# Attention on fp32r halves, sums sent out as features by tokens, and the two score tiles of a step together between two pairs of weight tiles

## Chip, cores and metric

One core of one Trainium2 chip runs the whole program. The metric is the device time of one execution in microseconds, from the first to the last instruction with what lies around them; the time of a kernel is the median of its runs.

## The reference

Two layers, each with a feed-forward block, a mixing block and the feed-forward block again, on x of 4 sequences of 1024 tokens with 128 features. The change touches the attention of the first layer only:

```python
# 16 query heads of 8 features, 4 key/value heads, each shared by 4 query heads
q, k = rope(layernorm(x) @ w_q), rope(layernorm(x) @ w_k)
v = layernorm(x) @ w_v
scores = einsum('bhqd,bhkd->bhqk', q, k) / sqrt(8)
x = x + (softmax(scores) @ v) @ w_o
```

The other stages (token mixing with a squared relu and a sigmoid gate, a mixture of 8 experts with the best 2 chosen and a shared one, a linear recurrence) stay as they are.

## The kernel before

The program is a row of stages, each a block in which the five engines run their own instruction lists and wait for each other by semaphores: load, token mixing, `project_stage`, `attention_stage`, `attention_out_stage`, token mixing, the experts, the recurrence, the experts, the output. Between two stages all engines meet.

`project_stage` goes over 8 chunks of 512 tokens. It turns the normalized tokens, multiplies them with the weights of queries, keys and values, rotates queries and keys, and splits each into three bf16 parts (`PARTS = 3`): the number, what is left of it, and what is left of that. The parts go to memory (`query_parts`, `key_parts`).

`attention_stage` goes over 16 units (`U`), a unit being one sequence and one key head with its four query heads. `Units.load` brings a unit's parts in so that each of the 3 x 3 products of parts has its own rows: 72 rows (`SPLIT`) for 8 features. A unit is worked on in two passes. Pass 1 (`pass1`, L724) puts queries as weights against the keys: a tile of 128 queries by 1024 keys in one of two double banks `s1_ps`, of which VectorE takes the maximum of each row (`take_maximum`, L816). Per unit these are 32 tiles, 16 in each half (512 queries for each of four heads). The maxima are transposed on TensorE (`turn_maxima`, L732), negated and split in two bf16 parts on VectorE, and sent by SyncE as two more rows under the queries (`put_maxima`, rows 72 and 73, against which the keys have ones), so that pass 2 gives scores less their maxima. Pass 2 (`scores`, L740) puts 128 keys as weights against 512 queries in one of two banks `st_ps`; ScalarE takes the exponential (L890) into `weights`, and `values` (L750) multiplies four of these with the values of the key tile, one head in each 32 columns of the array, into the bank `pv_ps`. The values have a column of ones, so that the sums of the weights come out with them. At the end of a half VectorE copies the sums (L842), TensorE transposes them (`turn_sums`, L761), and VectorE divides them (L848, L851) into `k.attended`.

The order of TensorE's work is written out in `half_unit`: a half-unit has 8 steps (`kt`), and a step has two scores of this unit, the values of the step before, two more scores, and two tiles of pass 1 of the next unit, of two matmuls each. At `kt == 1` the sums of the last half are turned, at `kt == 3` the maxima of the next. So pass 1 of one unit runs beside pass 2 of the one before; the first unit's pass 1 runs alone, and the last unit's pass 2 too, there with four score banks (`score_bank`).

SyncE's queue holds, per unit, the loads of the unit after next for pass 1 and of the next for pass 2 (12 transfers), and the maxima's rows. `attention_out_stage` gathers `k.attended` by tokens on ScalarE (L916), turns it (L225), copies it (L922), multiplies with the output weights (L938), adds to x (L947) and takes the statistics for the next norm (L218).

Of the kernel before, what the change touches and what calls it, by code (L numbers as in the profile page):

```python
# [10 lines left out]
F32 = mybir.dt.float32  # L11
# [114 lines left out]
def recycle_stage(k):  # L126


    nc = k.nc
    numbers = sorted(sem.num for sem in k.used)  # L130
    with nc.Block() as block:
        @block.sync
        def _(sp):
            sp.sem_clear(range(numbers[0], numbers[-1] + 1))
    assert numbers == list(range(numbers[0], numbers[-1] + 1)), numbers
    for sem in k.used:
        nc.release_semaphore(sem)
    k.used.clear()
# [215 lines left out]
PARTS = 3  # L354
SPLIT = PARTS * PARTS * HD
AUG = SPLIT + 2
VW = 32
# [18 lines left out]
class Units:  # L376

    LOADS = 2 * PARTS
# [3 lines left out]
    def __init__(self, k, ctx, qd, kd):  # L382
        self.qd, self.kd = qd, kd
        self.q_parts = [k.sb(f"q_parts{c}", [P, PARTS, CH], BF16, ctx) for c in range(self.BUFFERS)]
        self.k_parts = k.sb("k_parts", [P, PARTS, CH], BF16, ctx)
# [9 lines left out]
    def load(self, sp, q, kk, sem, u):  # L395

        unit_q, unit_k = self.qd[ds(u, 1), :, :, :, :, :], self.kd[ds(u, 1), :, :, :]
        for a in range(PARTS):
            rows = slice(a * HD * PARTS, (a + 1) * HD * PARTS)
            sp.dma_start(kk[rows, :], unit_k.rearrange("u d i t -> (u d i) t")).then_inc(sem, 16)  # L400

            sp.dma_start(q[rows, :, :, :], unit_q[:, :, a, :, :, :].rearrange("u d (b h) r t -> (u d) b (h r t)", b=1)
                         .to_broadcast([HD, PARTS, G * T])).then_inc(sem, 16)
# [16 lines left out]
    def load1(self, sp, u, j):  # L420
        self.load(sp, self.q1[j], self.k1[j], self.q1_in[j], u)

    def load2(self, sp, u, j):
        self.load(sp, self.q2[j], self.k2[j], self.q2_in[j], u)


def project_stage(k, w, units):
# [7 lines left out]
    s = {n: k.sem(n) for n in ("xn_ready turned xt_ready q_ready q_turned q_rotated q_split1 q_rest q_split2 q_split3 "  # L435
                               "k_ready k_turned k_rotated k_split1 k_rest k_split2 k_split3 v_ready v_copied v_filled "
                               "tables_in ones_set").split()}
# [6 lines left out]
    tables_k = nc.inline_tensor(np.ascontiguousarray(table_k), name="rope_tables_k").ap()  # L444
    with ExitStack() as ctx:
        def pair(name):
            return [k.sb(f"{name}{c}", [P, CH], ctx=ctx) for c in range(2)]

        xn = [k.sb(f"xn{c}", [P, TC, D], ctx=ctx) for c in range(2)]
        xt = [k.sb(f"xt{c}", [P, CH], ctx=ctx) for c in range(XT)]  # L450
        q_cos, q_sin, rot, rest = (pair(n) for n in ("q_cos", "q_sin", "rot", "rest"))
        cos, sin = k.sb("cos", [P, T], ctx=ctx), k.sb("sin", [P, T], ctx=ctx)
        cos_k, sin_k, k_cos, k_sin, k_rot, k_rest = (k.sb(n, [P, CH], ctx=ctx) for n in
                                                     "cos_k sin_k k_cos k_sin k_rot k_rest".split())
# [8 lines left out]
        def _(sp):  # L463
            start(sp, [*units.q1_in, *units.q2_in])
            for dst, src in ((cos, tables[0]), (sin, tables[1]), (cos_k, tables_k[0]), (sin_k, tables_k[1])):
                sp.dma_start(dst[:, :], src).then_inc(s["tables_in"], 16)
            for n in range(QUAD):
                sp.wait_ge(s["q_split3"], n + 1)
                units.store_queries(sp, n)
            sp.wait_ge(s["k_split3"], 1)  # L470
# [5 lines left out]
            sp.wait_ge(s["ones_set"], 2)  # L476
# [3 lines left out]
        def _(pool):  # L480
            for n in range(CHUNKS + 1):
                c = n % 2
                if n < CHUNKS:
                    pool.wait_ge(s["q_turned"], n + 1)
                    wait_if(pool, s["q_rest"], n - 1)
# [6 lines left out]
                if n == 1:  # L492

                    pool.wait_ge(s["q_rotated"], 2)
                    for j, k2 in enumerate(units.k2):
                        pool.memset(k2[64:AUG, :], 1.0).then_inc(s["ones_set"], 1)
                        pool.wait_ge(s["ones_set"], j + 1)
                if n > 0:
                    c, parts = (n - 1) % 2, q_parts[(n - 1) % QB]
                    pool.wait_ge(s["q_split2"], n)  # L500
                    pool.tensor_tensor(parts[:, 2, :], rest[c][:, :], parts[:, 1, :], ALU.subtract)\
                        .then_inc(s["q_split3"], 1)

        @block.vector
        def _(dve):
# [12 lines left out]
            for n in range(CHUNKS + 1):  # L518
# [6 lines left out]
                if n > 0:  # L525

                    c = (n - 1) % 2
                    dve.wait_ge(s["q_split1"], n)
                    wait_if(dve, s["q_split3"], n - 2)
                    dve.tensor_tensor(rest[c][:, :], rot[c][:, :], q_parts[(n - 1) % QB][:, 0, :], ALU.subtract)\  # L530
                       .then_inc(s["q_rest"], 1)
# [8 lines left out]
                if n > 0 and n % QUAD == 0:  # L540
                    dve.wait_ge(s["k_split1"], n // QUAD)
                    wait_if(dve, s["k_split3"], n // QUAD - 1)
                    dve.tensor_tensor(k_rest[:, :], k_rot[:, :], k_parts[:, 0, :], ALU.subtract).then_inc(s["k_rest"], 1)
                    dve.wait_ge(s["k_split2"], n // QUAD)
# [1117 lines left out]
```

## Time and profile before

| | before |
|---|---|
| median of 3 runs | 1635.24 us (1632.47 to 1635.45) |
| the profiled execution | 1635.16 us |
| its span | 1633.4 us |
| granted clock of TensorE, mean | 0.917 |
| TensorE busy | 1413.8 us, 87% |
| VectorE busy | 1085.0 us, 66% |
| ScalarE busy | 893.8 us, 55% |
| GpSimd busy | 342.3 us, 21% |
| moved by DMA | 85.33 MB, 52 GB/s over the span |

Attention, from the first pass-1 matmul to the last division, lies from 118 to 903 us of the span. The busy times are those in which an engine has at least one instruction in flight; register work and waits don't count. A granted clock of 1.00 is 2.4 GHz, of 0.50 it is 1.2 GHz.

### The profile page before, as it was taken

How to read it: one execution, taken by the hardware profiler on the slowest of the kernel's cores; microseconds unless marked ns; L12 is line 12 of the kernel's file. 1: busy time of each engine (PE TensorE's matmuls, PEld its weight loads, DVE VectorE, ACT ScalarE, POOL GpSimd, SP SyncE). 2: the span in 40 equal slices, each digit the busy share in tenths (PEclk: the TensorE clock that was granted, in tenths of full speed). 3: DMA queues.
4: the chain of work that ended last, by engine and by line, in shares of the span. 5: the costliest groups of instructions: out<-in, count | busy, mean ns of one | idle time of the engine just before them, and what ended most of it. 6: DMA issues, size and time to landing. Idle time of an engine off the chain costs nothing. (4 is left out here: it accounts for less than half of the span.)

```text
span 1633.4 us, 28910 instructions
## 1 busy us (share of the span) xinstructions
PE 1413.8 (87%) x8120; PEld 759.1 (46%) x8121; DVE 1085.0 (66%) x1904; ACT 893.8 (55%) x1989; POOL 342.3 (21%) x343
## 2 busy tenths in 40 slices
PE   4778999999999999999999677949996587769991
PEld 3431333333333333333332465639995374469991
DVE  4879788888888888888883485415553765235552
ACT  5430677777777777777778653315453532135550
POOL 2240000000000000000000012754443205734444
PEclk9885999999999999999999786979998678979996
DMA  7623011111001111110100000122221201122215
GB/s 229 254 77 94 19 38 38 37 36 36 16 21 36 37 37 37 36 30 14 30 19 1 1 1 17 53 58 62 59 61 48 76 1 40 53 62 60 60 52 158
DMA packets 65985, 85.33 MB, mean 52 GB/s; under 512 B 13794, under 2 KB 54120, under 8 KB 63232
## 3 DMA queue, kind: packets, MB, share of 16 engines
q1 hardware_dynamic: 57216, 67.59, 14.2%
q0 software_dynamic: 8704, 16.93, 3.1%
q8 instruction: 34, 0.56, 0.1%
q14 instruction: 31, 0.25, 0.1%
HBM read 51.68 MB, written 33.57 MB: 52 GB/s over the span
## 5 line engine op out<-in xcount | busy, mean ns | idle before, releaser
L816 DVE TENSOR_REDUCE attend_maxima<-attend_s 128x1 f32<-128x1024 f32 x512 | 603.1, 1220 | 100.1 <-PE attend_s L724 99.1
L890 ACT ACTIVATE attend_weights<-attend_st 128x512 f32<-128x512 f32 x992 | 538.4, 594 | 227.7 <-PE attend_st L740 227.7
L740 PE MATMUL attend_st<-mix_q,mix_k 74*128 74x512 bf16 x992 | 309.8, 387 | 0.3 <-ACT attend_weights L890 0.3
L724 PE MATMUL attend_s<-mix_k,mix_q 72*128 72x512 bf16 x1024 | 281.5, 396 | 12.8 <-SPq L63 7.9
L750 PE MATMUL attend_pv<-attend_weights,attend_v 128*32 128x512 f32 x2048 | 274.5, 608 | 0.6 <-ACT attend_weights L890 0.6
L740 PEld LDWEIGHTS attend_st<-mix_q,mix_k 74*128 74x128 bf16 x992 | 77.5, 97 | 311.1 <-ACT attend_weights L890 280.2
L1362 POOL DMA_INDIRECT results<-moe_y,moe_index x144 | 141.5, 983 | 186.4 <-DVE moe_y L1178 180.2
L724 PEld LDWEIGHTS attend_s<-mix_k,mix_q 72*128 72x128 bf16 x1024 | 98.1, 99 | 154.6 <-DVE attend_maxima L816 31.7
L1161 DVE TENSOR_TENSOR moe_hidden<-moe_silu,moe_up 128x352 f32<-128x352 f32 x144 | 75.1, 521 | 124.8 <-ACT moe_silu L1329 117.0
L705 POOL COPY attend_v<-mix_values 128x256 f32 (+1 forms) x16 | 6.4, 400 | 699.7 <-PE attend_pv L750 697.4
L1329 ACT ACTIVATE moe_silu<-moe_gate 128x352 f32<-128x352 f32 x144 | 66.8, 464 | 149.9 <-PE moe_up L1262 149.9
L1285 PE MATMUL moe_down<-w_down,moe_ht 128*128 (+1 forms) x864 | 121.0, 276 | 0.1
L1285 PEld LDWEIGHTS moe_down<-w_down,moe_ht 128*128 128x128 f32 (+1 forms) x864 | 107.7, 191 | 1.4 <-issue 0.7
L1303 ACT ACTIVATE moe_sh_silu<-moe_gate 128x512 f32<-128x512 f32 (+1 forms) x48 | 28.4, 596 | 103.9 <-PE moe_up L1199 103.9
L1168 DVE TENSOR_TENSOR moe_xt_lower<-moe_turn,moe_xt_upper 128x128 fp32r<-128x128 f32 x144 | 42.0, 292 | 64.4 <-ACT moe_xt_upper L1341 58.1
L1354 POOL DMA_INDIRECT slots<-recur_moe_rows,recur_moe_slot x64 | 61.3, 958 | 98.3 <-DVE recur_moe_slot L1134 79.1
L1071 DVE TENSOR_TENSOR moe_sh_hidden<-moe_sh_silu,moe_up 128x512 f32<-128x512 f32 (+1 forms) x48 | 32.7, 685 | 70.3 <-ACT moe_sh_silu L1303 70.3
L1354 POOL DMA_INDIRECT slots<-mix_moe_rows,mix_moe_slot x64 | 63.5, 991 | 70.7 <-DVE mix_moe_slot L1134 51.5
L1279 PE MATMUL moe_turn<-ident,moe_rows 128*128 128x128 f32 x144 | 40.4, 280 | 43.2 <-DMA moe_rows<-slots 41.6
L1273 PE MATMUL moe_ht<-ident,moe_hidden 128*128 128x128 f32 (+1 forms) x432 | 71.5, 274 | 2.8 <-issue 2.0
L750 PEld LDWEIGHTS attend_pv<-attend_weights,attend_v 128*32 128x32 f32 x2048 | 40.4, 108 | 68.6 <-issue 67.1
L1341 ACT ACTIVATE moe_xt_upper<-moe_turn 128x128 fp32r<-128x128 f32 x144 | 40.4, 280 | 51.2 <-PE moe_turn L1279 51.2
(219 smaller groups left out, 1931.7 us busy)
## 6 DMA issues: line engine op xcount, KB each, us to landing
mix_q<-query_parts SPq DMA_DIRECT2D x96, 192.0 KB
slots<-filler SPq DMA_DIRECT2D x16, 585.0 KB, 15.9
moe_rows<-slots SPq DMA_DIRECT2D x144, 65.0 KB, 1.8
mix_k<-key_parts SPq DMA_DIRECT2D x96, 48.0 KB
recur_both<-results SPq DMA_DIRECT2D x4, 1024.0 KB, 9.6
output_both<-results SPq DMA_DIRECT2D x4, 1024.0 KB, 9.6
query_parts<-mix_q_parts SPq DMA_DIRECT2D x24, 128.0 KB, 2.3
results<-moe_y,moe_index POOLq DMA_INDIRECT x144
```

What stands on the lines that cost most here:

```text
L724: last = pe.matmul(s1_ps[m % 2][:, j * CH:(j + 1) * CH], q1[n % 2][:, half, r, t * P:(t + 1) * P], k1[n % 2][:, j * CH:(j + 1) * CH], star ...
L740: pe.matmul(bank, k2[n % 2][:, kt * P:(kt + 1) * P], q2[n % 2][:, half, r, :], start=True, stop=True).then_inc(s["st_full"], 1)
L750: last = pe.matmul(pv_ps[r * 32:(r + 1) * 32, :], v2[n % 2][:, kt, :], weights[kt % 2][:, r, :], start=(kt == 0), stop=(kt == KT - 1))
L816: dve.reduce_max(maxima[n % 2][:, half, m % G, m // G:m // G + 1], s1_ps[m % 2][:, :], AX.X)\
L890: act.activation(weights[kt % 2][:, r, :], score_bank(i, n, m * 4 + r)[0], ACT.Exp, scale=SCALE)\
L1161: dve.tensor_tensor(hidden[j % 2][:, :], silu[j % 2][:, :], up_ps[j % 2][:, 0:F], ALU.mult)\
L1168: dve.tensor_tensor(xt_lower[q][:, :], turn_ps[:, 0:P], xt_upper[q][:, :].bitcast(F32), ALU.subtract)\
L1273: last = pe.transpose(ex_ht_ps[0:width, h, :], hidden[(j - 1) % 2][:, first:first + width], k.ident[:, :])
L1285: last = pe.matmul(down_ps[j % 2][:, 0:D], ht[j % 2][0:width, h, :], w["down"][0:width, ds(e, 1), h, :].rearrange("p a f -> p (a f)"), sta ...
L1329: act.activation(silu[j % 2][:, :], gate_ps[j % 2][:, 0:F], ACT.Silu).then_inc(x["ex_silu_done"], 1)
L1354: pool.indirect_dma_start(slots[:, :], bass.IndirectOffsetOnAxis(m["slot"][c][:, n:n + 1], 0), m["rows"][c][:, n, :], None).then_inc(scatt ...
L1362: pool.indirect_dma_start(results[:, :], bass.IndirectOffsetOnAxis(index[j][:, :], 0), y[j][:, :], None, bounds_check=B * T * CHOICES - 1, ...
```

## The change

Queries and keys are split into two fp32r halves instead of three bf16 thirds, so the 2 x 2 products of parts take 32 rows (`SPLIT`) and with the two rows of the maxima 34 (`AUG`). They are kept twice in the tiles, from row 0 and from row 64 (`SIDE`): for pass 1 the two 512 halves of the keys lie at the two sides, for pass 2 the odd and the even heads. Two matmuls that stand together then use separate rows of the array, each into a bank of its own. In pass 1 the two additional rows are zeros, read from memory. Each part has twice the bytes; a unit's loads are 8 (pass 1) and 12 transfers (pass 2).

```diff
-PARTS = 3
+PARTS = 2
 SPLIT = PARTS * PARTS * HD
 AUG = SPLIT + 2
+SIDE = 64
+PAIRS = G // 2
+ROWS = SIDE + AUG
...
-        self.q1 = [k.sb(f"q1{j}", [SPLIT, 2, G, CH], BF16, ctx) for j in range(2)]
-        self.k1 = [k.sb(f"k1{j}", [SPLIT, T], BF16, ctx) for j in range(2)]
-        self.q2 = [k.sb(f"q2{j}", [AUG, 2, G, CH], BF16, ctx) for j in range(2)]
-        self.k2 = [k.sb(f"k2{j}", [AUG, T], BF16, ctx) for j in range(2)]
+        self.q1 = [k.sb(f"q1{j}", [ROWS, 2, G, CH], F32R, ctx) for j in range(2)]
+        self.k1 = [k.sb(f"k1{j}", [ROWS, CH], F32R, ctx) for j in range(2)]
+        self.q2 = [k.sb(f"q2{j}", [ROWS, 2, G // PAIRS, CH], F32R, ctx) for j in range(2)]
+        self.k2 = [k.sb(f"k2{j}", [ROWS, T], F32R, ctx) for j in range(2)]
```

In `project_stage` the second remainder and the third part fall away for queries and for keys. The order on TensorE becomes: scores 0 and 1, both pass-1 tiles, scores 2 and 3, the values of the step before. There are three score banks everywhere; the bank of the small transposes is gone.

```diff
+            def fill(n, half, m, into):
+                t, r = m // G, m % G
+                for side in range(2):
+                    rows = slice(side * SIDE, side * SIDE + AUG)
+                    last = pe.matmul(into[:, side * CH:(side + 1) * CH],
+                                     q1[n % 2][rows, half, head(r), t * P:(t + 1) * P],
+                                     k1[n % 2][rows, :], start=True, stop=True)
+                last.then_inc(s["s1_full"], 1)
...
             def scores(i, n, half, kt, r):
+                m = kt * 4 + r
+                rows, g = place(r)
+                back = (1, 0, 2)[m] if m < BANKS else BANKS - m - 1
+                after(pe, s["exp_done"], unit(i, n) * 64 + half * 32 - back)
+                pe.matmul(st_ps[m % BANKS][:, :], k2[n % 2][rows, kt * P:(kt + 1) * P],
+                          q2[n % 2][rows, half, g, :], start=True, stop=True).then_inc(s["st_full"], 1)
...
                 for kt in range(KT):
                     scores(i, n, half, kt, 0)
                     scores(i, n, half, kt, 1)
+                    between(i, n, half, kt, 0)
+                    between(i, n, half, kt, 1)
+                    scores(i, n, half, kt, 2)
+                    if kt == 1 and exists(*following(i, n, half)[:2]):
+                        turn_maxima(*following(i, n, half))
+                    scores(i, n, half, kt, 3)
                     if kt:
                         values(i, n, half, kt - 1)
```

The maxima are negated and split by VectorE at the start of a half, before they are transposed (`minus`, 128 x 32); the transpose goes to the corner of `pv_ps` (`maxima_ps`), so it waits until ScalarE has copied the sums of the last half out of that bank, and the first values of the half wait until ScalarE has copied the maxima out.

```diff
+            def turn_maxima(i, n, half):
+                h = unit(i, n) * 2 + half
+                pe.wait_ge(s["m_split"], nth(h + 1))
+                after(pe, s["m_copied"], h)
+                after(pe, s["o_copied"], h - 1)
+                pe.transpose(maxima_ps, minus[:, :, :].rearrange("p a m -> p (a m)"), k.ident[:, :])\
+                  .then_inc(s["m_turned"], 1)
...
                     for r in range(G):
                         act.wait_ge(s["st_full"], nth(u * 64 + m * 4 + r + 1))
+                        act.activation(weights[kt % 2][:, r, :], st_ps[(kt * 4 + r) % BANKS][:, :], ACT.Exp, scale=SCALE)\
                            .then_inc(s["exp_done"], 1)
+                        if kt == 1 and r == 0 and exists(*following(i, n, half)[:2]):
+                            copy_maxima(*following(i, n, half))
+                    if kt == 0 and before:
+                        copy_sums(i, *before)
```

The sums are no longer transposed and divided: SyncE sends them to memory as they stand, features by tokens (`Attended.send`, four transfers per half), and they are read back with a row per feature (`Attended.load`) together with the sums of the weights. These are inverted on VectorE (a reciprocal of 512 elements in a row), spread over the 128 features by a matmul with a table of ones (`widen`), multiplied in (`normalize`), projected (`project`) and added. Six of the eight chunks (`EARLY`) are done so beside the last unit's pass 2, a `widen` or a `project` between scores 1 and 2 of twelve steps; the last two follow in `attention_out_stage`, which has nothing else left.

```diff
+            def between(i, n, half, kt, tile):
+                step = half * KT + kt
+                if exists(i, n + 1):
+                    pass1(i, n + 1, half, 2 * kt + tile)
+                elif tile == 1 and 1 <= step <= 2 * attended.EARLY:
+                    if step % 2:
+                        widen(step // 2)
+                    else:
+                        project(step // 2 - 1)
```

## Rows read from the trace of the kernel before

**Rows 1.** The page: busy time, share of the span, instructions of each engine.
```profile
PE 1413.8 (87%) x8120; PEld 759.1 (46%) x8121; DVE 1085.0 (66%) x1904; ACT 893.8 (55%) x1989; POOL 342.3 (21%) x343
```

**Rows 2.** The page, costliest groups: out<-in xcount | busy, mean ns | idle before.
```profile
L816 DVE TENSOR_REDUCE attend_maxima<-attend_s 128x1 f32<-128x1024 f32 x512 | 603.1, 1220 | 100.1 <-PE attend_s L724 99.1
...
L890 ACT ACTIVATE attend_weights<-attend_st 128x512 f32<-128x512 f32 x992 | 538.4, 594 | 227.7 <-PE attend_st L740 227.7
...
L750 PE MATMUL attend_pv<-attend_weights,attend_v 128*32 128x512 f32 x2048 | 274.5, 608 | 0.6 <-ACT attend_weights L890 0.6
```

**Rows 3.** Timeline, TensorE, one step: start us, us, engine, line, op, xcount.
```profile
397.12 0.60 PE L740 MATMUL attend_st<-mix_q,mix_k 74*128 74x512 bf16 x2
397.56 1.03 PE L724 MATMUL attend_s<-mix_k,mix_q 72*128 72x512 bf16 x4
398.43 0.65 PE L740 MATMUL attend_st<-mix_q,mix_k 74*128 74x512 bf16 x2
399.01 1.06 PE L750 MATMUL attend_pv<-attend_weights,attend_v 128*32 128x512 f32 x8
400.00 0.60 PE L740 MATMUL attend_st<-mix_q,mix_k 74*128 74x512 bf16 x2
```

**Rows 4.** Timeline, TensorE: the maxima's transposes of two half-units in turn.
```profile
263.48 0.28 PE L732 MATMUL attend_small<-ident,attend_maxima 128*16 128x128 f32 x1
...
287.00 0.28 PE L732 MATMUL attend_small<-ident,attend_maxima 128*16 128x128 f32 x1
```

**Rows 5.** Timeline, last unit, without pass 1 beside it.
```profile
868.49 1.08 ACT L890 ACTIVATE attend_weights<-attend_s 128x512 f32<-128x512 f32 x2 [1.04 <-PE attend_s L740]
...
869.13 0.10 PEld L740 LDWEIGHTS attend_s<-mix_q,mix_k 74*128 74x128 bf16 x1 [0.53 <-ACT attend_weights L890]
...
876.10 0.10 PEld L740 LDWEIGHTS attend_s<-mix_q,mix_k 74*128 74x128 bf16 x1 [0.31 <-ACT attend_weights L890]
...
876.43 0.16 PEld L750 LDWEIGHTS attend_pv<-attend_weights,attend_v 128*32 128x32 f32 x8 [0.23 <-issue]
...
877.42 0.11 PEld L740 LDWEIGHTS attend_st<-mix_q,mix_k 74*128 74x128 bf16 x2 [0.84 <-ACT attend_weights L890]
...
877.91 1.08 ACT L890 ACTIVATE attend_weights<-attend_st 128x512 f32<-128x512 f32 x2
```

**Rows 6.** Timeline, TensorE, routed experts: fp32r matmuls of 352 columns.
```profile
1122.92 0.42 PE L1258 MATMUL moe_gate<-mix_upper_gate,moe_xt_upper 128*128 x1
...
1123.18 0.32 PE L1259 MATMUL moe_gate<-w_gate,moe_xt_upper 128*128 x1
...
1123.34 0.33 PE L1258 MATMUL moe_up<-mix_upper_up,moe_xt_upper 128*128 x1
```

**Rows 7.** Windows: us, busy PE, PEld, DVE, ACT, POOL; clock, DMA, GB/s.
```profile
130.00:135.00 5.00, 4.43 (x10) 0.52 (x8) 5.00 (x5) 0.00 (x0) 0.00 (x0) 0.50 0.80 258
...
175.00:180.00 5.00, 5.00 (x30) 1.43 (x29) 4.92 (x6) 3.71 (x7) 0.00 (x0) 1.00 0.02 3
...
950.00:960.00 10.00, 8.17 (x53) 6.29 (x52) 9.86 (x22) 6.95 (x15) 2.07 (x2) 1.00 0.01 2
```

**Rows 8.** Timeline: attention's first exponentials, its last values, the output stage's end.
```profile
156.35 1.09 ACT L890 ACTIVATE attend_weights<-attend_st 128x512 f32<-128x512 f32 x2 [37.94 <-PE attend_st L740]
...
900.17 1.07 PE L750 MATMUL attend_pv<-attend_weights,attend_v 128*32 128x512 f32 x8 [0.57 <-ACT attend_weights L890]
...
919.68 0.88 DVE L218 BATCH_NORM_STATS2 stats<-x 128x6 f32<-128x128 f32 x4
```

**Rows 9.** Timeline, VectorE: reciprocals of 16 and of 32 elements.
```profile
902.75 0.26 DVE L848 RECIPROCAL attend_den<-attend_small 128x16 f32<-128x16 f32 x1 [0.75 <-PE attend_small L761]
...
921.98 0.35 DVE L114 RECIPROCAL rstd<-root 128x32 f32<-128x32 f32 x1 [0.39 <-ACT root L108]
```

**Rows 10.** Timeline, VectorE: the last split of the keys in projection.
```profile
116.16 0.69 DVE L545 TENSOR_TENSOR mix_k_parts<-project_k_rest,mix_k_parts 128x512 bf16<-128x512 f32 x1 [0.70 <-ACT mix_k_parts L598]
```

**Rows 11.** The page, DMA issues: op xcount, KB each, us to landing.
```profile
query_parts<-mix_q_parts SPq DMA_DIRECT2D x24, 128.0 KB, 2.3
```

More of the change, by code:

```diff
@@ L129, in recycle_stage @@
     nc = k.nc
-    numbers = sorted(sem.num for sem in k.used)
+    runs = []
+    for number in sorted(sem.num for sem in k.used):
+        if runs and number == runs[-1][-1] + 1:
+            runs[-1].append(number)
+        else:
+            runs.append([number])
     with nc.Block() as block:
@@ L133, in _ @@
         def _(sp):
-            sp.sem_clear(range(numbers[0], numbers[-1] + 1))
-    assert numbers == list(range(numbers[0], numbers[-1] + 1)), numbers
+            for run in runs:
+                sp.sem_clear(range(run[0], run[-1] + 1))
     for sem in k.used:
@@ L690, in _ @@
                 sp.wait_ge(sem, count)
+            attended.load_spread(k, sp, spread_in)
             put_maxima(0, 0, 0)
[L692 to L696 removed]
+            run(sp, half_unit)
+            sp.wait_ge(s["o_copied"], nth(2 * U))
+            attended.send(sp, o_sb[1], U - 1, 1, o_out[1])
+            for j in range(2):
+                sp.wait_ge(o_out[j], nth(SENT * U))
         @block.gpsimd
@@ L715, in _ @@
         def _(pe):
-            def pass1(i, n, half, m):
-                step = half * 16 + m
-                if not (isinstance(i, int) and unit(i, n) == 0 and step < 2):
-                    after(pe, s["s1_max"], unit(i, n) * 32 + step - 1)
-                t, r = m // G, m % G
-                for j in range(2):
-                    last = pe.matmul(s1_ps[m % 2][:, j * CH:(j + 1) * CH], q1[n % 2][:, half, r, t * P:(t + 1) * P],
-                                     k1[n % 2][:, j * CH:(j + 1) * CH], start=True, stop=True)
-                last.then_inc(s["s1_full"], 1)
@@ L728, in turn_maxima @@
-            def turn_maxima(i, n, half, scaled):
-                pe.wait_ge(s["s1_max"], nth(unit(i, n) * 32 + (half + 1) * 16))
-                after(pe, s["o_scaled"], scaled)
-                pe.transpose(small_flat[0:G * HT, 0:P], maxima[n % 2][:, half, :, :].rearrange("p g t -> p (g t)"),
-                             k.ident[:, :]).then_inc(s["m_turned"], 1)
-            def scores(i, n, half, kt, r):
-                m = half * 32 + kt * 4 + r
-                bank, ahead = score_bank(i, n, m)
-                after(pe, s["exp_done"], unit(i, n) * 64 + m + 1 - ahead)
-                pe.matmul(bank, k2[n % 2][:, kt * P:(kt + 1) * P],
-                          q2[n % 2][:, half, r, :], start=True, stop=True).then_inc(s["st_full"], 1)
+            def fill(n, half, m, into):
+                t, r = m // G, m % G
+                for side in range(2):
+                    rows = slice(side * SIDE, side * SIDE + AUG)
[3 more added lines that the diff above has]
+                last.then_inc(s["s1_full"], 1)
```

450 lines of the change are left out of this document (241 added, 209 removed).

## The prediction

> **What bounds the kernel now.** I read the profile from the coarse to the fine. The busy line of the page puts TensorE first, with 1413.8 us of 1633.4, ahead of VectorE and ScalarE [rows 1]; that is a mean over stages, so it only says where to begin. The costliest groups then show that four lines of attention hold the most work: the maximum over a score tile, the exponential, the score matmuls and the sums of values [rows 2]. Attention is 16 units of two half-units, each of 8 steps. The timeline of one step shows what ends last: from one pair of score matmuls to the same pair of the next step it is 400.00 - 397.12 = 2.88 us, and TensorE has matmuls in flight all of it: a score pair 0.44, four pass-1 matmuls 0.87, a score pair 0.58 with what lies before the values, and the values 0.99 [rows 3]. In the same 2.88 us VectorE needs two maxima of 603.1/512 = 1.18, 2.36 in all [rows 2], and ScalarE four exponentials. A pair of these ends 1.08 after its start and one takes 0.59, so they follow each other 0.49 apart: 1.96 a step [rows 2, 5]. TensorE therefore sets the step. The transposes of the maxima, one per half-unit, stand 23.52 us apart [rows 4], that is eight steps and 0.48 for the two groups of transposes. Thirty such half-units make 705.6 of the 1633.4 us.
>
> **The score products.** The bf16 thirds have 72 or 74 rows and fill the array from top to bottom; the fp32r halves have 34 rows and stand at rows 0 and 64, so two of them can run side by side. The first question is what fp32r costs. In the routed experts three fp32r matmuls of 352 columns begin at 1122.92, 1123.18 and 1123.34: 0.16 apart in the stream, and 0.26 for the first, whose weights had to be loaded first [rows 6]. 352 columns at 2.4 GHz are 0.147, so an fp32r matmul costs one column per cycle and 0.016 more; scaled by columns, 512 take 0.22 to 0.24 against 0.215 for bf16 (half of 0.44) [rows 3, 6]. The weight load that nothing hides is 0.26 - 0.16 = 0.10, no more than with bf16, where one score matmul and its load are 0.33 [rows 5].
> The second question is whether two of them overlap. The trace of before has no matmuls in separate rows. Its nearest row is that of the values, which stand in separate columns: 8 matmuls of 0.61 each are through in 1.06 [rows 2, 3], where one after another at 0.43 would take over 3. So matmuls in separate parts of the array overlap fully in that form. I take full overlap also for rows, because both matmuls of a pair write separate banks and neither waits for the other. Then the eight score matmuls of a step cost four times 0.23, and TensorE has 4 x 0.23 + 0.99 + 0.14 (the second change between wide and narrow tiles, 0.58 - 0.44) = 2.05 us of work per step instead of 2.88. The other end of the bound is no overlap: 8 x 0.235 + 1.13 = 3.01.
> The Trainium skill ("TensorEngine Tiling (Array Packing)", Key Properties) says that different tiles load and multiply in parallel, but that a change of tiling mode drains the engine. The trace agrees with the second half in its 0.13 to 0.14 on either side of the values [rows 3, 5]. By the first half alone one would expect 2.05 us a step, which the other engines don't allow.
>
> **What is late next.** Not TensorE's sum, but a chain between TensorE and ScalarE. With three score banks the fourth score of a step waits for the first exponential of the same step, and the values stand behind that score in TensorE's queue, with the first score of the next step behind them. I add it up from the last unit, which already runs without pass 1: from the load of the fourth score to the values 876.43 - 876.10 = 0.33; from the values to the next first score 877.42 - 876.43 = 0.99; from there to its exponential 877.91 - 877.42 = 0.49; the exponential 0.594; and 0.05 until the load it releases (868.49 + 0.59 to 869.13) [rows 2, 5]. That is 2.45, and with 0.02 to 0.03 more for each of the two fp32r matmuls in it 2.50 us. VectorE's two maxima (2.36) and ScalarE's four exponentials (1.96) lie inside it. VectorE could still be the end at 2.41 with its two small operations per half-unit, and a delay where the two chains meet could give 2.65: these are the bounds of the step. I take 2.51.
> Per half-unit comes what stands at its border. ScalarE now copies the sums (0.6, the price of an exponential of that size) and the maxima (up to 0.3), 0.9 in all. Of its 8 x (2.51 - 1.96) = 4.4 us of slack this takes a fifth, but it stands at one place: the copy of the sums waits for the last values, the transpose of the maxima waits for that copy since both use the bank of the sums, and in TensorE's queue the fourth score, the values and the next step wait behind that transpose. I price this at 0.3 (bounds 0 and the whole 0.9). A half-unit is then 8 x 2.51 + 0.3 = 20.4 us, and thirty of them give 30 x (23.52 - 20.4) = **94 us less**. VectorE needs 16 x 1.18 + 0.45 = 19.3 of the 20.4 and is hidden; if the chain were shorter, 19.3 would be the end.
> SyncE issues 20 loads per unit instead of 12 and four small ones per maxima instead of two; at under 1 us each they lie inside 41 us. The sums that are sent out, four transfers a half-unit, have two buffers and land in about the 2.3 us of the parts [rows 11]. Nothing on the path waits for them before the end. Removed beside the path are VectorE's copy, reciprocal and scaling and TensorE's five transposes.
>
> **The first unit's maxima alone.** This stretch is VectorE's: 5.00 busy of 5.00, at 1.2 GHz (clock 0.50) [rows 7]. Its 32 maxima cost the same. The main loop begins cold as well: from the first exponential to that of the last unit it is 868.49 - 156.35 = 712.1 us for 705.6 of half-units, 6.5 for the slow start [rows 5, 8]; with fewer columns to stream I take 2 off (bounds +5 and -4).
>
> **Projection.** Five operations per chunk of queries become three, but TensorE sets that pace. Of the last keys the second split and the third fall away from the path: 0.69 and the 0.70 of waiting ahead of it [rows 10]. That is 2 us less, or nothing if the loads of doubled bytes take it.
>
> **The last unit and the output.** Without pass 1 a step is now ScalarE's 1.96: from 868.49 to 900.17 there are sixteen [rows 5, 8]. With three banks instead of four the chain above holds here too, 2.50, so 16 x 0.53 = 8.5 us more. Twelve of the steps get a widening or a projection, 0.86 us of fp32 columns (two passes of 0.43) and a change of mode, between the second and the third score; 0.33 + 0.86 + 0.26 = 1.45 against the 0.49 + 0.594 + 0.05 = 1.13 that the fourth score waits anyway: about 0.4 each, 5 us. A first wait for the inversion costs 1: a reciprocal is 0.26 for 16 and 0.35 for 32 elements in a row, 5.6 ns an element, so some 3 us for 512 [rows 9]. Sum: **14 more** (bounds 8 and 20). In return the output stage shrinks from eight chunks to two: now it lasts from the last sums at 903 [rows 9] to the last statistics at 920.6 [rows 8], then a transfer out and one in (2.3 each and their issue), an inversion of 3, and two chunks of some 3 each partly at the low clock. With the longer tail behind the last values I get **1 less** (bounds -5 and +5).
>
> **The sum.** -94 - 2 - 2 + 14 - 1 = -85. The profiled execution took 1635.16 us, 0.08 under the median of 1635.24, so the sum made on it holds for the median: **1550 us**, 0.948 of before. With the step at 2.41 it is 1525; with the step at 2.65 and a border of 0.9 it is 30 x 1.7 = 52 more, 1602.
>
> **Rivals.**
> No overlap of rows (slower): if the second matmul of a pair waits for the first, whether by its own weight load or since fp32r allows no split, TensorE's work is 3.01 a step, and with a border of 0.5 a half-unit is 24.6. That is 1.1 more than now: +32 in the loop and +9 around it, **1676**. The point from which it decides is a pair of 0.43: a half-unit of 23.22 just pays for the 9 around the loop, which is (23.22 - 0.5)/8 = 2.84 a step, and without the 1.13 of the values and the changes four times 0.43. For it speaks that no row shows it working, against it the values' columns. Chance 0.14.
> Half overlap: weight loads of 0.10 to 0.19 each [rows 6] pace the pairs at 0.33. The stretch between the values and the fourth score grows to 4 x 0.33, the step to 2.65 to 2.7, a half-unit to 21.8: 52 less in the loop and 9 more around it, **1592**. Chance 0.12. The Trainium skill ("TensorE: Matmul & The Clock Gate", Part 3) gives a speedup of 3.07 for four row tiles; scaled to two that is an estimated 1.5 times, a pair of about 0.31, which would be this rival. No run here has shown it.
> The clock falls (mostly slower): today TensorE streams in the loop without a gap and its clock is 1.00. After the change it pauses in every step: 0.92 + 0.86 of 2.51 are columns. In the first unit's pass it also pauses at every tile and the clock stays at 0.50; in the token mix it is in flight 8.17 of 10 us and keeps 1.00 [rows 7]. A loop that held the low clock would have 4 x 0.45 + 2.0 = 3.8 a step, +0.9 x 240 = +216: 1850. It would then be full, and a full engine got its clock back at the loop's start, so a mixed 1600 to 1700 is likelier. Chance 0.08.
> VectorE ends last: a step of 2.41, **1525**. Chance 0.14, beside the forecast.
> That the sums' way out does nothing is no case of its own: it is the +13 of the ends.
>
> **How the numbers follow.** Forecast (the chain, 1535 to 1580) 0.52; VectorE 0.14; half overlap 0.12; no overlap 0.14; clock 0.08. All but the last two are faster by more than 0.2% (3.3 us, about what a measurement of this kernel can tell from no change), and a third of the clock's cases too: 0.80 faster, 0.02 within, 0.18 slower. Held at 1520 and 1640 the range leaves out no overlap and most of the clock's cases, 0.20 together.
>
> **What would show it.** Right: transposes of maxima about 20.4 us apart; pairs of score matmuls of which both start within 0.1 us; ScalarE idle about 0.5 a step waiting for the first score; TensorE's weight loads waiting for exponentials; VectorE near 0.94 busy; last unit about 46 us; clock 1.00. Wrong: starts of a pair 0.23 apart (no overlap), the step's gaps all waiting for VectorE (its rival), a clock below 1 in the loop. The forecast fails most easily in the chain's 2.50, as each 0.1 there is worth 24 us.

## The result, and the profile after

The changed kernel takes **1942.47 us** (median of 4 runs, 1941.52 to 1944.87) against 1635.01 for the kernel before: 1.1887 times as long (95% interval 1.1866 to 1.1907), where 1550 was forecast and 1640 was the end of the range. The profiled execution took 1944.87, its span is 1942.7, and TensorE's mean granted clock in it is 0.668 instead of 0.917.

The page of the changed kernel, with the busy line, the clock's line of the 40 slices, and the costliest groups, answers to [rows 1, 2]:

```profile
PE 1709.0 (88%) x7976; PEld 939.1 (48%) x7977; DVE 1058.2 (54%) x1809; ACT 902.7 (46%) x2003; POOL 339.2 (17%) x343
...
PEclk9865555555555555555555558779799967889996
...
L914 DVE TENSOR_REDUCE attend_maxima<-attend_s 128x1 f32<-128x1024 f32 x512 | 601.9, 1220 | 424.5 <-PE attend_s L808 424.5
L979 ACT ACTIVATE attend_weights<-attend_st 128x512 f32<-128x512 f32 x1024 | 553.8, 592 | 423.6 <-PE attend_st L833 419.7
L845 PE MATMUL attend_pv<-attend_weights,attend_v 128*32 128x512 f32 x2048 | 485.0, 1041 | 0.0
```

VectorE and ScalarE do the same work in the same times as before, and each now waits some 420 us for TensorE, where the maximum waited 99 and the exponential 228 [rows 2]. The matmuls of the values, which the change doesn't touch, take 1041 ns instead of 608 [rows 2]. So the loss isn't in what was changed, but in the engine's speed. The windows (us; busy PE, PEld, DVE, ACT, POOL; clock, DMA share, GB/s) of the changed kernel say since when, and answer to [rows 7]:

```profile
150.00:650.00 500.00, 499.33 (x1925) 198.35 (x1929) 289.51 (x273) 270.37 (x509) 2.80 (x7) 0.50 0.13 33
650.00:1150.00 500.00, 500.00 (x1935) 198.32 (x1927) 286.97 (x270) 270.44 (x509) 2.80 (x7) 0.50 0.12 31
...
1165.00:1170.00 5.00, 5.00 (x23) 1.56 (x26) 2.25 (x6) 2.46 (x5) 0.00 (x0) 0.77 0.00 0
1170.00:1200.00 30.00, 29.50 (x178) 11.81 (x171) 10.57 (x29) 22.83 (x43) 0.00 (x0) 1.00 0.02 4
1200.00:1205.00 5.00, 4.17 (x16) 1.04 (x16) 0.00 (x0) 2.73 (x6) 0.00 (x0) 0.64 0.00 0
```

The clock stands at 0.50, 1.2 GHz, for a thousand microseconds in which TensorE has a matmul in flight all the time. It rises in the last unit, right after the first projection of the output (fp32 over 128 rows, from 1163.48) has stood among the score matmuls, and falls again between 1200 and 1205, the last projection being through at 1196.

One step on the timeline of the changed kernel (start us, us, engine, line, op, xcount; in brackets the idle time before and what ended it), against [rows 3]:

```profile
501.37 0.79 PE L833 MATMUL attend_st<-mix_q,mix_k 34*128 34x512 f32 x2
...
501.96 1.05 PE L808 MATMUL attend_s<-mix_k,mix_q 34*128 34x512 f32 x4
502.20 1.08 ACT L979 ACTIVATE attend_weights<-attend_st 128x512 f32<-128x512 f32 x2 [1.70 <-PE attend_st L833]
...
502.82 0.82 PE L833 MATMUL attend_st<-mix_q,mix_k 34*128 34x512 f32 x2
502.85 0.29 PEld L833 LDWEIGHTS attend_st<-mix_q,mix_k 34*128 34x128 f32 x1
...
503.57 1.93 PE L845 MATMUL attend_pv<-attend_weights,attend_v 128*32 128x512 f32 x8
...
505.44 0.79 PE L833 MATMUL attend_st<-mix_q,mix_k 34*128 34x512 f32 x2
```

The step is 505.44 - 501.37 = 4.07 us, not 2.88. The four pass-1 matmuls take 502.82 - 501.96 = 0.86, and 512 columns at 1.2 GHz alone are 0.43: two run at a time, the rows do overlap. What ends the step is the forecast's chain with TensorE's links at the low clock: from the load of the fourth score to the values 503.57 - 502.85 = 0.72, the values to the next first score 505.44 - 503.57 = 1.87, to its exponential 502.20 - 501.37 = 0.83, the exponential 0.59, and 0.06 until the load that it releases. The maxima's transposes stand 33.38 apart, where [rows 4] had 23.52:

```profile
490.33 0.39 PE L824 MATMUL attend_pv<-ident,attend_minus 128*32 128x128 f32 x1
...
523.71 0.39 PE L824 MATMUL attend_pv<-ident,attend_minus 128*32 128x128 f32 x1
```

The stretches add up to the whole. Two moments of the changed kernel, the last unit's first exponential and the load for the last values:

```profile
1153.16 2.08 ACT L979 ACTIVATE attend_weights<-attend_st 128x512 f32<-128x512 f32 x4 [1.82 <-PE attend_st L833]
...
1207.42 0.20 PEld L845 LDWEIGHTS attend_pv<-attend_weights,attend_v 128*32 128x32 f32 x4 [0.66 <-issue]
```

The first exponential starts at 151.33 instead of 156.35, 5.0 earlier. From there to the last unit's first exponential (at 1153.16) it is 1001.8 instead of 712.1, +289.7. From that to the start of the last values (1207.42) 54.3 instead of 31.7, +22.6. From there to the last statistics (1228.92) 21.5 instead of 19.5, +2.0 [rows 5, 8]. That is +309.3, and the spans differ by 309.3. The loop is the loss.

### The profile page after: what moved, and what is told of

Its sections match the earlier page's. It is cut to its first block and busy times, and to the rows that moved or that the text cites. A ratio compares the mean times of both kernels' runs of the same rounds, so it can differ in the third digit from the quotient of the medians.

```text
span 1942.7 us, 29314 instructions
## 1 busy us (share of the span) xinstructions
PE 1709.0 (88%) x7976; PEld 939.1 (48%) x7977; DVE 1058.2 (54%) x1809; ACT 902.7 (46%) x2003; POOL 339.2 (17%) x343
## 5 line engine op out<-in xcount | busy, mean ns | idle before, releaser
L979 ACT ACTIVATE attend_weights<-attend_st 128x512 f32<-128x512 f32 x1024 | 553.8, 592 | 423.6 <-PE attend_st L833 419.7
L845 PE MATMUL attend_pv<-attend_weights,attend_v 128*32 128x512 f32 x2048 | 485.0, 1041 | 0.0
L833 PEld LDWEIGHTS attend_st<-mix_q,mix_k 34*128 34x128 f32 x1024 | 223.9, 290 | 482.0 <-ACT attend_weights L979 395.1
L833 PE MATMUL attend_st<-mix_q,mix_k 34*128 34x512 f32 x1024 | 427.7, 738 | 1.9 <-ACT attend_weights L979 1.9
L808 PE MATMUL attend_s<-mix_k,mix_q 34*128 34x512 f32 x1024 | 278.8, 636 | 16.5 <-DVE attend_maxima L914 11.1
L808 PEld LDWEIGHTS attend_s<-mix_k,mix_q 34*128 34x128 f32 x1024 | 168.3, 327 | 56.6 <-DVE attend_maxima L914 27.7
L845 PEld LDWEIGHTS attend_pv<-attend_weights,attend_v 128*32 128x32 f32 x2048 | 51.0, 138 | 110.6 <-ACT attend_weights L979 95.7
```

The source lines that it names most:

```text
L808: last = pe.matmul(into[:, side * CH:(side + 1) * CH], q1[n % 2][rows, half, head(r), t * P:(t + 1) * P], k1[n % 2][rows, :], start=True, ...
L833: pe.matmul(st_ps[m % BANKS][:, :], k2[n % 2][rows, kt * P:(kt + 1) * P], q2[n % 2][rows, half, g, :], start=True, stop=True).then_inc(s[" ...
L845: last = pe.matmul(pv_ps[head(r) * 32:(head(r) + 1) * 32, :], v2[n % 2][:, kt, :], weights[kt % 2][:, r, :], start=(kt == 0), stop=(kt == ...
L979: act.activation(weights[kt % 2][:, r, :], st_ps[(kt * 4 + r) % BANKS][:, :], ACT.Exp, scale=SCALE)\
```

## The experiments

Two theories stood at the start. **Pauses** (A): the change leaves TensorE waits in each step, and these keep the clock down. **Rows** (B): matmuls that fill few rows of the array don't bring the clock up, however closely they follow. A third, **the start** (C): the loop would hold a high clock, if it had it once. All experiments are edits of the changed kernel, but for the one that edits the kernel before. Those without an interval are one run each.

### A warm start

```diff
                     fill(0, half, m, s1_ps[m % 2])
+            for _ in range(20):
+                pe.matmul(st_ps[2][:, :], k.ident[:, :], <512 columns of x>, start=True, stop=True)
```

> The changed kernel with 20 fp32 matmuls of 128 x 128 by 512 columns on TensorE between the first unit's pass 1 and the loop, so that the loop begins at the high clock. Theory A (the pauses of TensorE in each step lose the clock, in whatever rows its columns stream): the clock is 1.00 at the loop's start, falls to 0.50 within some 10 to 20 us, steps go back to 4.07 us, and the whole is 1942 plus some 10 for the burst. Theory C (only the cold start is at fault, a warm loop would hold the clock): steps of 2.5 us at clock 1.00 throughout, about 1570 us. Theory B (packed rows count for less) expects what A expects here.

Measured: 1961.61 us. The windows of the run with the burst (columns as above):

```profile
155.00:169.00 14.00, 14.00 (x34) 6.06 (x32) 0.00 (x0) 0.00 (x0) 0.00 (x0) 1.00 0.00 0
170.00:175.00 5.00, 4.68 (x21) 1.44 (x18) 4.62 (x4) 3.92 (x9) 0.00 (x0) 0.89 0.02 4
175.00:180.00 5.00, 5.00 (x22) 1.87 (x20) 2.36 (x2) 2.26 (x5) 0.00 (x0) 0.50 0.19 41
```

The burst of full-height fp32 matmuls brings the clock to 1.00, the loop starts with it at 169, and loses it at about 174, after a step and a half. The start is out: the loop itself is what doesn't hold the clock.

### More of the same matmuls

Each pass-1 tile of the loop is computed twice, so that TensorE has no pause left.

```diff
-                for side in range(2):
+                for side in [0, 1] * times:
...
-                fill(n, half, m, s1_ps[m % 2])
+                fill(n, half, m, s1_ps[m % 2], times=2)
```

> The changed kernel with each pass-1 tile of the loop computed twice in the same packed form, 0.46 us more of columns per step at the high clock and 0.86 at the low. Theory A (pauses): TensorE has no pause left at the low clock, the clock comes back to 1.00 near the loop's start, the step is 2.75 us and the whole about 1600 us. Theory B (34 rows per matmul do not count as a full array): the clock stays 0.50, the step grows to some 4.9 us, the whole to about 2140 us.

Measured: 2115.45 us. A window over the loop:

```profile
200.00:700.00 500.00, 500.00 (x2081) 212.86 (x2077) 247.87 (x233) 233.17 (x438) 2.81 (x7) 0.50 0.10 26
```

TensorE streams all the time: the values after the fourth score now wait for no other engine. The clock doesn't rise before the last unit. Pauses are out for this kind of matmul.

### A full-height filler

```diff
+                if m % 2:
+                    pe.matmul(s1_ps[1][:, 0:256], k.ident[:, :], <256 columns of x>, start=True, stop=True)
                 fill(n, half, m, s1_ps[m % 2])
```

> The changed kernel with one more fp32 matmul of 128 rows by 256 columns (two passes, 0.43 us together at the high clock) ahead of the second pass-1 tile of each step, into the bank that this tile then overwrites. Theories A and B both expect the clock back at 1.00 and about 1600 us; together with the run with the packed tiles twice it tells A from B. If the clock stays 0.50 here too, about 2140 us and neither holds.

Measured: 1695.78 us, clock 0.906; about 1600 was expected. The same kind of addition as in the run before, work that nobody needs, but over 128 rows; and the kernel becomes 247 us faster. The clock rises at about 183 us and stays at 1.00. TensorE's timeline of one step with the filler:

```profile
500.60 0.50 PE L835 MATMUL attend_st<-mix_q,mix_k 34*128 34x512 f32 x2
500.94 0.40 PE L808 MATMUL attend_s<-mix_k,mix_q 34*128 34x512 f32 x2
501.27 0.70 PE L817 MATMUL attend_s<-x,ident 128*128 128x256 f32 x2
501.90 0.50 PE L808 MATMUL attend_s<-mix_k,mix_q 34*128 34x512 f32 x2
...
503.56 0.50 PE L835 MATMUL attend_st<-mix_q,mix_k 34*128 34x512 f32 x2
```

2.96 a step, of which the filler holds 0.63. A packed pair beside a change of tiling (of how many rows and columns of the array a matmul uses) is 0.33 (501.27 - 500.94).

### Unpacked: 34 rows or 98

Both take the pairs apart, one matmul after another. The first uses rows 0 to 33 for all of them, the second rows 0 to 97 (the gap filled with zeros), so both halves at once.

```diff
-                    rows = slice(side * SIDE, side * SIDE + AUG)
+                    rows = slice(0, AUG)
```

and the same for pass 2.

> The changed kernel with all score matmuls on rows 0 to 33, so that no two overlap; the products of the rows at 64 are left out and those of the first side are computed in their place, so the scores are not the reference's. This is the rival of no overlap by itself. Theory A: TensorE streams without a pause, clock 1.00, step 3.0 us, about 1676 us. Theory B: 34 rows alone count for less, the clock stays 0.50 and the step is about 5.5 us, some 2280 us.

Measured: 2339.73 us.

```diff
-                    rows = slice(side * SIDE, side * SIDE + AUG)
+                    rows = slice(0, ROWS)
```

and the same for pass 2.

> The run with all score matmuls one after another, but over rows 0 to 97 instead of 0 to 33 (rows 34 to 63 hold zeros). Each matmul then adds the products of both sides, so the scores are not the reference's; number, columns and order of the matmuls are those of the run on one side, 2339.73 us. Theory B (matmuls within a half of the rows do not count in full for the clock): the clock is 1.00 in the loop, the step 3.0 us, about 1680 us. If instead the fp32r form or the new waits lose the clock, it stays 0.50 and the time at 2340 us.

Measured: 1689.18 us. The same window of the run over 34 rows, then of that over 98:

```profile
200.00:700.00 500.00, 500.00 (x1426) 236.73 (x1424) 212.66 (x200) 200.25 (x377) 2.00 (x5) 0.50 0.09 22
```

```profile
200.00:700.00 500.00, 495.16 (x2610) 257.77 (x2610) 388.28 (x364) 363.39 (x687) 4.03 (x10) 1.00 0.17 43
```

The loop's instructions, their order, type, columns and waits are the same; only the rows differ. With 34 rows TensorE is in flight 500 of 500 us at 0.50, with 98 it is 495 of 500 at 1.00. The Trainium skill ("TensorE: Matmul & The Clock Gate", Part 1) ties the clock to how busy the engine has been recently; by that the first of these two would be at least as fast as the second. The measurement speaks otherwise, and it decides. The second is also the forecast's rival without overlap as a kernel of its own: a step of 3.04 where 3.01 was worked out, 1689 where 1676 was.

### Pass 1 over 98 rows, pass 2 packed

```diff
-                    rows = slice(side * SIDE, side * SIDE + AUG)
+                    rows = slice(0, ROWS)
...
-                                     k1[n % 2][rows, :], start=True, stop=True)
+                                     k1[n % 2][rows, side * CH:(side + 1) * CH], start=True, stop=True)
```

> The changed kernel with pass 1 over 98 rows (the keys' rows from 32 on are zeros, a whole row of 1024 keys at one side), so its four matmuls a step run one after another over the whole height, while the scores of pass 2 stay packed in pairs. Theory B: the full-height columns of pass 1 (0.92 us a step) and of the values (0.86) hold the clock at 1.00; the step is 2 pairs of 0.33, 0.92, a change of 0.1 and 1.0 for the values, 2.6 to 2.75 us; the whole about 1600 us, faster than before. Theory A (pauses) expects 1.00 as well, since less of the step is idle; a theory by which any packed pair keeps the clock low expects 0.50 and about 2000 us.

Measured: 1738.65 us, 1.0643 of before (1.0622 to 1.0664), where about 1600 was expected. In the profiled run (1731.11 us, mean clock 0.891) the clock is 0.50 until about 246 us of the span and 1.00 from there. Two more runs took 1736 and 1741 at 0.886, and one, which the interval leaves out, 1795.51 at 0.850: with this mixture the share of time at the low clock isn't the same in every run. Why is open. TensorE's timeline of a step at the high clock:

```profile
501.40 0.49 PE L839 MATMUL attend_st<-mix_q,mix_k 34*128 34x512 f32 x2
501.83 1.21 PE L814 MATMUL attend_s<-mix_k,mix_q 98*128 98x512 f32 x4
502.97 0.49 PE L839 MATMUL attend_st<-mix_q,mix_k 34*128 34x512 f32 x2
503.39 1.06 PE L851 MATMUL attend_pv<-attend_weights,attend_v 128*32 128x512 f32 x8
504.39 0.49 PE L839 MATMUL attend_st<-mix_q,mix_k 34*128 34x512 f32 x2
```

A pair between two changes of tiling takes 0.42 to 0.43, as much as two matmuls in turn, and four full ones with a change at either end 1.14, against 0.87 for four in [rows 3]. The step is 504.39 - 501.40 = 2.99, against 2.6 to 2.75 expected and 3.04 without any packing: the packing of pass 2 is nearly eaten by the changes.

### The kernel before with 64 rows

```diff
-                    last = pe.matmul(..., q1[n % 2][:, half, r, t * P:(t + 1) * P],
-                                     k1[n % 2][:, j * CH:(j + 1) * CH], ...)
+                    last = pe.matmul(..., q1[n % 2][0:64, half, r, t * P:(t + 1) * P],
+                                     k1[n % 2][0:64, j * CH:(j + 1) * CH], ...)
```

and the same for pass 2: bf16, unpacked, with the waits of before, over rows 0 to 63 instead of 72 and 74.

> The kernel before with its bf16 score matmuls over rows 0 to 63 instead of 72 and 74: the products of the last 8 rows and the maxima's two rows are left out. No order, wait, load or type changes. Theory B by halves of the array (a matmul of at most 64 rows uses one half): the clock falls to 0.50 in the loop, the step is about 5.5 us, some 2300 us. Theory B by share (64 rows is near 72): clock 1.00, 1635 us. A theory by which only fp32r or the waits of the change cost the clock: 1635 us too.

Measured: 1773.84 us, clock 0.846. Windows of this run:

```profile
200.00:400.00 200.00, 200.00 (x596) 45.78 (x593) 91.06 (x94) 77.05 (x142) 0.81 (x2) 0.50 0.06 15
...
430.00:440.00 10.00, 10.00 (x40) 2.75 (x39) 5.17 (x6) 4.78 (x9) 0.00 (x0) 0.69 0.14 44
440.00:600.00 160.00, 160.00 (x892) 46.83 (x891) 136.43 (x141) 116.77 (x216) 1.21 (x3) 1.00 0.10 28
```

The clock stays at 0.50 from the loop's start to about 435, and then at 1.00 to its end, with the same instructions in either state. The kernel before has its high clock 12 us after the loop starts [rows 7, 8]. So neither fp32r nor the packing is needed to lose the clock; eight or ten rows less are enough to lose it for 280 us. Neither form of the rows' theory expected that, 2300 by halves and 1635 by share. The run doesn't tell whether the number of rows matters here or that 64 rows fit into one half of the array, and what ends the low stretch isn't known from it.

### The pairs padded with zeros

Each matmul of a pair is given all 64 rows of its half of the array. Rows 34 to 63 and 98 to 127 are zeros, written once; no additional instruction runs in the loop.

```diff
-ROWS = SIDE + AUG
+ROWS = 2 * SIDE
...
-                    rows = slice(side * SIDE, side * SIDE + AUG)
+                    rows = slice(side * SIDE, (side + 1) * SIDE)
...
-            return slice(r % 2 * SIDE, r % 2 * SIDE + AUG), r // 2
+            return slice(r % 2 * SIDE, (r % 2 + 1) * SIDE), r // 2
```

> The changed kernel with each score matmul over 64 rows instead of 34: rows 34 to 63 and 98 to 127 of all four tiles hold zeros, loaded once in the projection stage. Number, order, columns, waits and packing of the matmuls are those of the changed kernel. Theory B (columns weigh for the clock by the rows that they fill, zeros or not): a packed pair now fills the array, the clock comes back to 1.00 soon after the loop's start; the step is then the chain between TensorE and ScalarE, 2.5 us, a half-unit 20.4, the whole about 1560 us (1540 to 1600). Theory A (pauses of TensorE): the pauses are those of the changed kernel, clock 0.50, 1942 us. If only rows with data other than zeros weigh, 1942 us too.

Measured: **1584.54 us** (1581.46 to 1587.79), **0.9692** of before (0.9672 to 0.9713), clock 0.908. The window, and the timeline of one step, of the padded kernel:

```profile
200.00:700.00 500.00, 498.56 (x3021) 180.06 (x3019) 447.42 (x422) 403.73 (x798) 4.57 (x12) 1.00 0.20 52
```

```profile
501.59 0.50 PE L841 MATMUL attend_st<-mix_q,mix_k 64*128 64x512 f32 x2
...
501.93 0.62 PE L816 MATMUL attend_s<-mix_k,mix_q 64*128 64x512 f32 x4
...
502.39 0.89 PE L841 MATMUL attend_st<-mix_q,mix_k 64*128 64x512 f32 x2
502.77 0.18 PEld L841 LDWEIGHTS attend_st<-mix_q,mix_k 64*128 64x128 f32 x1 [0.42 <-ACT attend_weights L987]
...
503.20 0.16 PEld L853 LDWEIGHTS attend_pv<-attend_weights,attend_v 128*32 128x32 f32 x8 [0.25 <-ACT attend_weights L987]
...
504.20 0.50 PE L841 MATMUL attend_st<-mix_q,mix_k 64*128 64x512 f32 x2
```

Zeros are enough: with them the changed kernel has its clock and beats both kernels, by 51 us against the one before where the forecast said 85. The four pass-1 matmuls take 502.39 - 501.93 = 0.46, that is 0.23 a pair at the high clock. The Trainium skill ("TensorEngine Tiling (Array Packing)", Key Properties) says that different tiles load and multiply in parallel, and the trace agrees; the estimate of 0.31 a pair, which the prediction worked out from the Trainium skill ("TensorE: Matmul & The Clock Gate", Part 3) beside its half overlap, doesn't hold here. The step is 2.61, ended by the chain: the fourth score's load waits for ScalarE.

### The fourth score behind the values

The values no longer stand behind the fourth score, which waits.

```diff
-                    scores(i, n, half, kt, 3)
                     if kt: values(i, n, half, kt - 1)
                     elif before: values(i, *before, KT - 1)
+                    scores(i, n, half, kt, 3)
```

> The padded kernel with the fourth score of each step behind the values of the step before instead of ahead of them, so that the values no longer wait for the first exponential of the step. If the chain (fourth score, values, first score, first exponential, fourth score) ends the step at 2.5 us, taking it apart leaves VectorE's two maxima as the end, 2.41 to 2.45 us, a half-unit of 19.6 to 19.9 and a time 15 to 20 us below that of the padded kernel. If TensorE's own work or VectorE ends the step already, the time is the same; if the exponentials now come late, it is longer.

Measured: 1619.73 us, 0.9906 of before (0.9882 to 0.9931), so 35 slower than the padded kernel where 15 to 20 faster was expected. Its timeline:

```profile
501.85 0.73 PE L841 MATMUL attend_st<-mix_q,mix_k 64*128 64x512 f32 x3
...
502.38 2.06 ACT L987 ACTIVATE attend_weights<-attend_st 128x512 f32<-128x512 f32 x4 [0.54 <-PE attend_st L841]
502.65 0.19 PEld L816 LDWEIGHTS attend_s<-mix_k,mix_q 64*128 64x128 f32 x2 [0.28 <-DVE attend_maxima L922]
502.85 2.35 DVE L922 TENSOR_REDUCE attend_maxima<-attend_s 128x1 f32<-128x1024 f32 x2 [0.24 <-PE attend_s L816]
503.04 0.18 PEld L841 LDWEIGHTS attend_st<-mix_q,mix_k 64*128 64x128 f32 x1 [0.19 <-ACT attend_weights L987]
...
503.46 0.16 PEld L853 LDWEIGHTS attend_pv<-attend_weights,attend_v 128*32 128x32 f32 x8 [0.25 <-ACT attend_weights L987]
...
504.46 0.73 PE L841 MATMUL attend_st<-mix_q,mix_k 64*128 64x512 f32 x3
```

Again 2.61 a step (504.46 - 501.85), and by the same chain, one score further on. With three banks the third score of a step waits for the exponential of the fourth score of the step before. That fourth score now stands right behind the values, and the values stand behind the third score: from the fourth score to its exponential 502.38 - 501.85 = 0.53, the exponential 0.60, 0.06 until the load of the third score, from there to the values 503.46 - 503.04 = 0.42, and from the values to the next fourth score 504.46 - 503.46 = 1.00. The edit has moved the wait from the fourth score to the third at the same price. VectorE isn't the end: it waits 0.24 for TensorE before each two maxima, and the third score's load comes 0.39 behind that of the second tile (503.04 - 502.65), where matmuls in the stream follow each other 0.23 apart, since it waits for ScalarE. A half-unit is 22.4 instead of 21.4: the border costs more, among other things since the first values wait for ScalarE's copy of the maxima. Thirty times that is most of the 35 us.

## Why the prediction was wrong

**The step that failed is the clock.** The prediction took the loop's clock as 1.00 and gave a loop at the low clock a small chance (0.08), and of that most to a mixed course, since "it would then be full, and a full engine got its clock back at the loop's start". The engine had a matmul in flight all the time and didn't get it back, in 1000 us, nor did it where no wait for another engine was left (each tile twice, and unpacked). The argument counted pauses and columns in flight; the runs show that this wasn't what set the clock here. By the rows that the matmuls fill, the loop has its high clock so: 34 rows, packed in pairs or not, doubled or not, never before the last unit; 64 rows (kernel before, cut) after some 280 us of the loop; pass 1 over 98 rows with packed 34-row scores after about 90; packed 34-row scores with a full-height filler after about 30; 72 and 74 rows (kernel before) after 12; 98 rows, and twice 64 with zeros, after about 10. The pair over 34 and 98 rows and the pair of changed and padded kernel differ in nothing else that TensorE does. That rows matter is shown. That they are all that matters is not: a pair over 34 rows fills 68 together, more than the 64 of the cut kernel, and has no high clock in the loop where that one gets it after 280 us. Why the runs in the middle rise when they do is open.

**The price of a held low clock** was put at 3.8 us a step and 1850 us. It is 4.07 and 1942. The prediction added up TensorE's own work; at 1.2 GHz too the chain ends the step, and three of its links about double: 2.45 became 4.07. The last unit was in part at the low clock as well (+22.6).

**The mechanisms** of the forecast can be read from the padded kernel, which is the change with its clock:
- Overlap of rows and fp32r's price: right. A pair is 0.23 in the stream.
- The chain as the end of the step: right, but 2.61 instead of 2.51. From the load of the fourth score to the values it is 503.20 - 502.77 = 0.43, not 0.33, and from the first score to its exponential 0.53, not 0.49; for the two together 0.05 had been added. The values 1.00, the exponential 0.59 and 0.05 hold. The mis-sized term is the fp32r weight load that nothing hides: the prediction put it at 0.10, "no more than with bf16", and alone it takes 0.18 here, where bf16's takes 0.10 [rows 5]. It isn't the half height: in the last unit of the kernel over 98 rows, unpacked, the same link is 0.43 too:

```profile
943.90 0.19 PEld L839 LDWEIGHTS attend_st<-mix_q,mix_k 98*128 98x128 f32 x1 [0.72 <-ACT attend_weights L985]
944.33 0.16 PEld L851 LDWEIGHTS attend_pv<-attend_weights,attend_v 128*32 128x32 f32 x8 [0.25 <-ACT attend_weights L985]
```

- The border: a half-unit is 21.37, and 21.37 - 8 x 2.61 = 0.5 instead of 0.3. Together the loop is 30 x (23.52 - 21.37) = 64.5 shorter, not 94.
- The first exponential starts at 151.55, 4.8 earlier; the 2 of projection were there (the first pass-1 tile starts 3 earlier), and the rest is the start of pass 1. From there to the last unit's first exponential it is 644.8 instead of 712.1, that is 67.3, of which 2.8 are a shorter cold start (2 forecast).
- The last unit: 16.6 more (14 forecast; the widenings and projections were put at about 0.4 a step, while the prediction's own terms give 1.45 - 1.13 = 0.32), and from its last values to the last statistics 1.1 more (1 less forecast). Four moments of the padded kernel's timeline that give both:

```profile
796.39 2.07 ACT L987 ACTIVATE attend_weights<-attend_st 128x512 f32<-128x512 f32 x4 [1.25 <-PE attend_st L841]
...
844.66 0.16 PEld L853 LDWEIGHTS attend_pv<-attend_weights,attend_v 128*32 128x32 f32 x8 [0.88 <-ACT attend_weights L987]
...
854.42 3.35 DVE L655 RECIPROCAL mix_q_parts<-mix_q_parts 64x512 f32<-64x512 f32 x1 [17.52 <-DMA mix_q_parts<-attended_sums]
...
865.22 0.87 DVE L223 BATCH_NORM_STATS2 stats<-x 128x6 f32<-128x128 f32 x4
```

With -4.8 - 67.3 + 16.6 + 1.1 = -54.4 for spans that differ by 53.9, the forecast's sum of -85 would have been 31 too far, 29.5 of it in the loop's step and border. The padded kernel's 1584 lies inside the range; what puts the changed kernel outside of it is the clock.

**The rivals**: no overlap and half overlap are out for this kernel (0.23 a pair). That VectorE ends the step is out in either order: the chain between TensorE and ScalarE ends it at 2.61, with 2.36 of maxima inside. The rival of the clock is what happened, in the form that the prediction held for the less likely one.

## What to carry to other kernels

Before matmuls are cut to fewer rows of the array, ask what becomes of the clock: the whole change was worth 51 us here with its clock (1635 to 1584), and the low clock cost 358 (1584 to 1942). Where the clock falls, look whether idle rows can be filled with zeros; in the loop it costs no instruction, and here it turned 1.19 times before into 0.97. In a chain, price each link for the type and the place in which it will stand: an fp32r weight load that nothing hides took 0.18 to 0.19 instead of bf16's 0.10, and next to one change of tiling or between two a pair of score matmuls took 0.33 or 0.43 instead of 0.23. When a wait is moved in a queue, follow the chain around once more: here it closed over the next score at the same 2.61.

## What the runs showed of the hardware

- Rows of zeros count for the clock: changed and padded kernel compute the same, and stand at 0.50 and 1.00.
- TensorE with a matmul in flight all the time can stay at 1.2 GHz for 1000 us and more (34 rows), and a kernel can stay at it for hundreds of microseconds and then leave it without a change in what it does (64 rows).
- A pair of half-height matmuls in separate rows takes as long as one: 0.43 at 1.2 GHz and 0.23 at 2.4 GHz for 512 columns of fp32r, one of the two standing at row 64.
- A weight load of 128 columns that nothing hides takes 0.18 to 0.19 us in fp32r, over 64 rows and over 98, and 0.10 in bf16 [rows 5].
- A reciprocal on VectorE over 512 elements in a row takes 3.35 us, 6.5 ns an element.
